# Weight low halves cut into 32 pieces in order of use, and block 1's hidden states split earlier

## The chip, the cores and the metric

One core of a Trainium2 chip runs the whole program. The engines are TensorE (PE in the profile), VectorE (DVE), ScalarE (ACT), GpSimd (POOL) and the queue of SyncE (SP), which issues the transfers. The metric is the device time of one execution in microseconds. The kernel before took 710.5 us in the median of three runs (707.18, 710.5 and 712.48).

## The reference, cut to what matters

The model is a feed-forward layer (FFN), a state-space attention layer and the same FFN again, each on a layer-normed input with a residual, over 2048 tokens of width 256:

```python
x = x + 0.5 * ffn(layernorm(x), ...)
x = x + attn(layernorm(x), ...)
x = x + 0.5 * ffn(layernorm(x), ...)

def ffn(h, W_q, keys, down_embed, up_embed, gate_w, up_w, down_w):
    queries = (h @ W_q).reshape(2, n, 64)
    routing = einsum('tnd,tdk->tnk', queries, keys)
    sx, sy = top_k(routing, 8)               # over 64 keys, both sides
    scores, pk = top_k(sx[:, :, None] + sy[:, None, :], 8)
    ew = silu(h . down_embed[indices]) * softmax(scores)
    mlp = (silu(h @ gate_w) * (h @ up_w)) @ down_w
    return mlp + ew @ up_embed[indices]
```

Only the first FFN, and of that its first block of tokens, is touched by the change.

## The kernel before, in words

**Two halves.** Matrix products of float32 quality are made from two rounded parts of each operand: a high half (ScalarE copies into the type fp32r) and a low half (what is left, by a subtraction). Each product is three matmuls: high by high, high by low, low by high (`split3`). This holds for the weights and for the hidden states `hT`.

**Blocks and units.** The 2048 tokens are four blocks of 512, indexed `i`. They are normed in the order 0, 2, 1, 3 (`NORDER`), since a query needs tokens of both sides. The FFN of a block is 12 units `u`: eight of kind F (`wg`, `wu` and `wd`, 128 hidden columns each) and four of kind E (`de`, `ue`, 128 experts each). For a unit TensorE runs `products(u)`, two units later `accumulate(u)`. Between them stand ScalarE's Silu (`hidden`, line 984 before), VectorE's product `gu` (`hidden`, line 597), ScalarE's high half (`hidden_hi`, line 990) and GpSimd's low half (`lo`, line 1290). An E unit has lines 996, 606, 1002 and 1294 for the same steps, and takes routing weights `W` that VectorE makes.

**Routing.** VectorE's `routing(i, S, part)` has parts 0 to 9: the maxima (part 0), their places and sums (part 1), ScalarE's exponential meanwhile (`scores(i, S, 2)`), the second maxima (2), softmax sums (3, 4, 5), and four parts (6 to 9) of tensors of 1024 elements a partition. GpSimd's `outer` makes four products for parts 7 and 9. For blocks 1 to 3 the routing runs beside the units of the block before. For block 0 it stands in `ffn(0)` itself, between the first units.

**The opening.** Each engine runs its own list in program order and waits on semaphores. In `ffn(0)`:

- VectorE: sums of the first two blocks (`first_sums`), `factors("even")` (a reciprocal root by small dependent steps), eight `normalized` tiles, the low half of `wq`, two constants, `transposed_lo` (low halves of `hT`) for two blocks, `factors("odd")`, and then units and routing parts in turn up to unit 5. After that `ffn_block` goes on with unit 6.
- GpSimd: constants, then the low halves of `wu`, `wg`, `wd` whole (2048 elements a partition each); of `de` and `ue` (1024 each) inside the first block, before `outer`.
- ScalarE: high halves of `wq`, `wu`, `wg` ahead of everything, of `wd`, `de`, `ue` ahead of unit 0's Silu.
- TensorE: transposes, `query(0)`, `query(1)`, then units 0 to 5 with the transposes and queries of the last two blocks (third and fourth in the order) between them, then a loop of two trips over `ffn_block`, and two more blocks with pieces of the attention's front.

A weight arrives from memory in a staging place within `work` (line 203), and its high and low halves are made from there.

Of the kernel before, what the change touches and what calls it, by code (L numbers as in the profile page):

```python
# [15 lines left out]

SEQ, DM, P = 2048, 256, 128
TILES = SEQ // P
GT = 4
# [26 lines left out]
def program(nc, A):  # L46
# [6 lines left out]
    with ctx:  # L53
# [148 lines left out]
        stage, at = {}, after_norm  # L202
        for name, t in (("wq", wq), ("wu", wu), ("wg", wg), ("wd", wd), ("de", de), ("ue", ue)):
            n = t.shape[2] * t.shape[3]
            if name == "wd":
                assert at <= after_routing
                at = after_routing
            stage[name] = work[0:t.shape[0], at:at + n]
            at += n
        assert at <= WORK["work"]  # L210
# [77 lines left out]
        SPLITS = [("wq", wq, "v"), ("wu", wu, "p"), ("wg", wg, "p"), ("wd", wd, "p"), ("de", de, "p"), ("ue", ue, "p")]  # L288
# [56 lines left out]
        def wait_split(eng, weights):  # L345

            for by, s in w_lo.items():
                eng.wait_ge(s, len([w for w in weights if w[2] == by]))
# [3 lines left out]
        def _(sync):  # L352
# [17 lines left out]
            for name in ("wq", "wu", "wg"):  # L370
                load(name)
# [10 lines left out]
            wait_split(sync, SPLITS)  # L382
# [15 lines left out]
        def _(dve):  # L398
# [252 lines left out]
            def front_early(u):  # L651
# [4 lines left out]
                elif u == NU:  # L656
                    wait_split(dve, SPLITS + SPLITS_A[:2])
# [59 lines left out]
            def ffn(L):  # L717
# [23 lines left out]
                transposed_lo(S, 2)  # L741
# [11 lines left out]
                if L == 0:  # L753
                    wait_split(dve, SPLITS)
                trips = BLOCKS - 2 if L == 0 else BLOCKS - 1
                with dve.Fori(0, trips) as i:
                    ch.enter(i, ROUTE + (GT if L == 0 else 0))
                    ffn_block(i, S, True, L)
                    ch.leave(trips)
                if L == 0:  # L760
                    ffn_block(BLOCKS - 2, S, True, L, front_early)
                    ffn_block(BLOCKS - 1, S, False, L, front_late)
                else:
                    ffn_block(BLOCKS - 1, S, False, L)
# [211 lines left out]
        def _(act):  # L976
# [64 lines left out]
            def ffn(L):  # L1041
# [26 lines left out]
                step(2, 0, S)  # L1068
                scores(0, S, 2)
                transposed_hi(2)  # L1070
                step(3, 0, S)
                query(2)
                step(4, 0, S)
                transposed_hi(3)
                query(3)
                step(5, 0, S)
                if L == 0:
                    wait_split(act, SPLITS)
                with act.Fori(0, BLOCKS - 2 if L == 0 else BLOCKS - 1) as i:
                    ffn_block(i, S, True)  # L1080
                if L == 0:
                    ffn_block(BLOCKS - 2, S, True, front_early)
                    ffn_block(BLOCKS - 1, S, False, front_late)
                else:
                    ffn_block(BLOCKS - 1, S, False)
# [195 lines left out]
        def _(pool):  # L1281
# [32 lines left out]
            def ffn_block(i, S, more, first=False, late=(), front=None, last=False):  # L1314
                for u in range(NU):
# [4 lines left out]
                    if u in late:  # L1320
                        split_lo(pool, gp, "p", SPLITS[u + 2:u + 3], u + 2)
# [524 lines left out]
```

## Time and profile before

| what | value |
|---|---|
| median of three runs | 710.5 us |
| lowest and highest | 707.18 and 712.48 us |
| the profiled execution's own time | 709.49 us |
| its span, first to last instruction | 707.7 us |
| TensorE busy | 637.1 us, 90% of the span |
| VectorE busy | 530.9 us, 75% |
| ScalarE busy | 317.0 us, 45% |
| GpSimd busy | 296.3 us, 42% |
| chain that ended last | TensorE 67%, VectorE 17%, issue 8%, ScalarE 5%, GpSimd 1% |
| mean granted clock of TensorE | 0.983 of full speed |

Times in the trace count from the first instruction. A share of busy time covers stages that have different limits, so it says little of one stage; the opening is read by the timeline. An instruction that is held up while it is already issued shows as a long one, not as idle time.

### The profile page before, as it was taken

The page shows a single profiled execution, that of the slowest core. Times are in us where ns is not written, and L with a number is a line of the kernel's source. Part 1 is how long each engine was busy: PE and PEld are TensorE (multiplying, and loading weights), DVE is VectorE, ACT ScalarE, POOL GpSimd, SP SyncE. Part 2 cuts the span into 40 slices and gives each one's busy share as a digit, 9 for nine tenths or more (in the row PEclk, how much of TensorE's full clock was granted, in tenths as well). Part 3 has the DMA queues.
Part 4 walks back from the last instruction along what each step waited for, and adds up shares of the span by engine and source line. Part 5 has one row for each costly group of instructions (what it writes and reads, how often), then busy time and mean ns, then how long its engine had stood idle before and what let it go on. Part 6 is the DMA issues. An engine that isn't in the chain of part 4 may idle for free.

```text
span 707.7 us, 11929 instructions
## 1 busy us (share of the span) xinstructions
PE 637.1 (90%) x3756; PEld 530.9 (75%) x3756; DVE 530.9 (75%) x1430; ACT 317.0 (45%) x577; POOL 296.3 (42%) x213
## 2 busy tenths in 40 slices
PE   0577999999998998898898989988889999999998
PEld 0566888988996975676666766665778989889887
DVE  4999869779986438596878869677889676586652
ACT  3454433524534434556655456553453534335322
POOL 5255573365634343333344243333035643643542
PEclk9999999999998998999999999999999999999999
DMA  9102000000000000000000000000000000000000
GB/s 341 74 1 69 0 1 1 0 0 0 2 1 1 1 0 1 1 1 0 1 0 0 0 0 0 0 0 1 1 1 1 2 31 0 19 11 0 30 0 31
DMA packets 6963, 11.06 MB, mean 16 GB/s; under 512 B 1040, under 2 KB 5904, under 8 KB 6544
## 3 DMA queue, kind: packets, MB, share of 16 engines
q1 hardware_dynamic: 6928, 10.63, 4.2%
q8 instruction: 18, 0.29, 0.2%
q14 instruction: 17, 0.14, 0.1%
HBM read 8.53 MB, written 2.10 MB: 15 GB/s over the span
## 4 chain that ended last, share of the span: by engine, by line
PE 67%; DVE 17%; issue 8%; ACT 5%; POOL 1%; SPq 1%; DVEq 0%; ACTq 0%; POOLq 0%
PE bank L1420 42%; PE bank L1566 16%; PE bank L1426 4%; PE bank L1720 3%; DVE work L802 2%; PE bank L1717 1%; DVE rs L427 1%; ACT work L1174 1%; DVE work L597 1%; DVE rs L434 1%; DVE work L585 1%; DVE stats L474 1%; SPq L354 1%; DVE equal L581 1%; DVE rs L424 1%
## 5 line engine op out<-in xcount | busy, mean ns | idle before, releaser
L1290 POOL TENSOR_TENSOR workr<-work,workr 128x512 fp32r<-128x512 f32 x64 | 99.1, 1549 | 173.3 <-ACT workr L990 173.3
L1420 PE MATMUL bank<-workr,wg 128*128 (+1 forms) x384 | 101.8, 401 | 3.4 <-DVE work L597 3.4
L1566 PEld LDWEIGHTS bank<-wd,workr 128*128 128x128 f32 x768 | 100.0, 191 | 5.1 <-POOL workr L1290 0.6
L1566 PE MATMUL bank<-wd,workr 128*128 128x256 f32 x768 | 102.7, 283 | 0.0
L1420 PE MATMUL bank<-workr,wu 128*128 (+1 forms) x384 | 99.0, 394 | 0.0
L1426 PE MATMUL bank<-cst,work 128*128 128x128 f32 (+1 forms) x368 | 57.9, 282 | 37.3 <-DVE work L479 24.9
L990 ACT ACTIVATE workr<-work 128x512 fp32r<-128x512 f32 x64 | 40.4, 631 | 107.2 <-PE bank L1566 54.8
L1420 PEld LDWEIGHTS bank<-workr,wu 128*128 128x128 f32 x384 | 73.5, 191 | 15.9
L1426 PEld LDWEIGHTS bank<-cst,work 128*128 128x128 f32 (+1 forms) x368 | 43.6, 146 | 53.7 <-issue 41.0
L1420 PEld LDWEIGHTS bank<-workr,wg 128*128 128x128 f32 x384 | 69.9, 193 | 15.9 <-DVE work L597 3.8
L597 DVE SCALAR_TENSOR_TENSOR work<-work,bank 128x512 f32<-128x512 f32 x64 | 43.7, 683 | 48.0 <-PE bank L1420 22.2
L1420 PE MATMUL bank<-workr 128*128 128x260 f32 (+3 forms) x444 | 64.6, 294 | 10.7 <-DVE workr L812 4.2
L1420 PEld LDWEIGHTS bank<-workr 128*128 128x128 f32 x444 | 57.2, 194 | 22.4 <-DVE workr L812 9.2
L802 DVE SCALAR_TENSOR_TENSOR work<-bank,small,work 128x256 f32<-128x256 f32 x120 | 57.2, 481 | 17.6 <-ACT work L1139 15.9
L1294 POOL TENSOR_TENSOR workr<-work,workr 128x512 fp32r<-128x512 f32 x31 | 41.4, 1335 | 46.3 <-ACT workr L1002 46.3
L984 ACT ACTIVATE work<-bank 128x512 f32<-128x512 f32 x64 | 38.1, 596 | 38.0 <-PE bank L1420 37.7
L1566 PEld LDWEIGHTS bank<-ue,workr 128*128 128x128 f32 x384 | 50.0, 191 | 3.1 <-issue 0.5
L1420 PE MATMUL bank<-workr,de 128*128 (+1 forms) x192 | 52.3, 407 | 0.0
L1566 PE MATMUL bank<-ue,workr 128*128 128x256 f32 x384 | 51.5, 284 | 0.1
L1372 POOL TENSOR_TENSOR adiag<-cst,work 128x1024 f32<-128x1024 f32 x16 | 30.4, 1897 | 45.5 <-DVE work L860 40.0
L1380 POOL TENSOR_TENSOR work<-work 128x512 f32<-128x512 f32 x16 | 20.6, 1286 | 65.5 <-ACT work L1181 65.5
L606 DVE SCALAR_TENSOR_TENSOR work<-work,bank 128x512 f32<-128x512 f32 x32 | 21.9, 686 | 33.9 <-ACT work L996 30.7
(151 smaller groups left out, 1159.0 us busy)
## 6 DMA issues: line engine op xcount, KB each, us to landing
x<-in_u SPq DMA_DIRECT2D x4, 512.0 KB, 6.5
out<-x SPq DMA_DIRECT2D x3, 512.0 KB, 3.0
work<-in_wu SPq DMA_DIRECT2D x1, 1024.0 KB, 5.6
work<-in_wg SPq DMA_DIRECT2D x1, 1024.0 KB, 7.6
work<-in_wd SPq DMA_DIRECT2D x1, 1024.0 KB, 11.6
work<-in_win SPq DMA_DIRECT2D x1, 640.0 KB, 3.6
work<-in_de SPq DMA_DIRECT2D x1, 512.0 KB, 10.8
work<-in_ue SPq DMA_DIRECT2D x1, 512.0 KB, 11.6
```

What stands on the lines that cost most here:

```text
L597: v.scalar_tensor_tensor(gu[:, f % 2, :], TG[:, f % 2, :], 2.0, bank[pair("F", f) + 1][:, :], ALU.mult, ALU.mult)\
L606: v.scalar_tensor_tensor(coef[:, c % 2, :], TP[:, c % 2, :], 2.0, bank[pair("E", c) + 1][:, :], ALU.mult, ALU.mult)\
L802: w = v.scalar_tensor_tensor(dst, ahead[:, BACK - TAPS + 1 + k:BACK - TAPS + 1 + k + AT], convw[:, c, k:k + 1], dst, ALU.mult, ALU.add)
L984: s.activation(TG[:, f % 2, :], bank[pair("F", f)][:, :], ACT.Silu).then_inc(S["tg"], 1)
L990: s.activation(gus[:, HI, f % 2, :], gu[:, f % 2, :], ACT.Copy).then_inc(S["guh"], 1)
L1290: gp.tensor_tensor(gus[:, LO, n % 2, :], gu[:, n % 2, :], gus[:, HI, n % 2, :].bitcast(fp32), ALU.subtract)\
L1294: gp.tensor_tensor(coefs[:, LO, n % 2, :], coef[:, n % 2, :], coefs[:, HI, n % 2, :].bitcast(fp32), ALU.subtract)\
L1372: gp.tensor_tensor(adiag[g][:, :].rearrange("p (h l) -> p h l", h=NH), tri_incl.unsqueeze(1).to_broadcast([P, NH, P]), a[:, q, g, :].unsqu ...
L1420: last = nc.tensor.matmul(out, lhsT, rhs, start=n == 0, stop=n == len(pairs) - 1)
L1426: last = nc.tensor.transpose(o, t, ident[0:n, 0:n])
L1566: last = nc.tensor.matmul(o, lhsT, rhs, start=u % NU == 0 and m == 0 and g % 2 == 0, stop=u == NU - 1 and m == 2, skip_group_check=True)
L1720: last = nc.tensor.matmul(bank[6][:, HD * h:HD * (h + 1)], Lx[:, g, h, :], xdt[:, g, HD * h:HD * (h + 1)], start=False, stop=h == NH - 1, ...
```

## The change

What it does, engine by engine:

- GpSimd's five whole subtractions become 32 of 256 elements a partition (`weights_lo`, in the order of the table `LO_AT`, by unit of block 0): 8 each of `wg`, `wu`, `wd` and 4 each of `de`, `ue`. The first starts when all eight tiles of the first two blocks are normed (a wait on `xn`).
- TensorE waits at each product and each accumulation of block 0 for its own piece (`wait_lo`), in place of one wait for all of them.
- ScalarE makes the high half of `wg` ahead of `wu`; that of `de` moves behind unit 3, that of `ue` behind unit 4. It makes block 1's high half of `hT` (`transposed_hi(2)`) ahead of the routing's exponential. Ahead of the high half of block 3's `hT` (`transposed_hi(3)`) it waits for the last piece of `wd`, since `wd` is now staged in that place.
- VectorE makes the low half of block 1 (`transposed_lo(2)`) between routing parts 0 and 1 in place of behind part 2, and puts unit 1 between the two sets of normed tiles.
- Staging places change: `wu` and `wd` in the float32 view `staged` of `workr`, the others in `work`.
- The first FFN's loops over blocks 0 and 1 on VectorE, ScalarE and TensorE are written out; the second FFN keeps its loops.
- SyncE loads `wg` ahead of `wu`, and waits for all 32 pieces before it loads the attention's weights.

```diff
+        LO_AT = {0: (("wg", 0), ("wu", 0), ("wg", 1), ("wu", 1), ("wg", 2), ("wu", 2), ("wd", 0)),
+                 1: (("wg", 3), ("wu", 3), ("wd", 1), ("wd", 2)), 2: (("wg", 4), ("wu", 4), ("wd", 3), ("wd", 4)),
...
+                 7: (("de", 2), ("ue", 1)), 8: (("de", 3), ("ue", 2)), 9: (("ue", 3),)}
@@ vector, ffn(0)
-                if L == 0:
-                    wait_split(dve, SPLITS[:3])
                 step(0, 0, S)
-                for n in (2, 3):
-                    dve.wait_ge(S["hps"], nth((n - 1) * KD))
-                    normalized(NORDER[n] * GT, xn[:, n % 2, :, :], GT, S["xn"])
+                dve.wait_ge(S["hps"], nth(KD))
+                normalized(NORDER[2] * GT, xn[:, 0, :, :], GT, S["xn"])
                 step(1, 0, S)
+                dve.wait_ge(S["hps"], nth(2 * KD))
+                normalized(NORDER[3] * GT, xn[:, 1, :, :], GT, S["xn"])
                 routing(0, S, 0)
+                transposed_lo(S, 2)
                 routing(0, S, 1)
                 step(2, 0, S)
                 routing(0, S, 2)
-                transposed_lo(S, 2)
@@ scalar, ffn(0)
-                    split_hi(SPLITS[3:])
-                    wait_split(act, SPLITS[:3])
+                    split_hi(SPLITS[3:4])
...
+                transposed_hi(2)
                 scores(0, S, 2)
-                transposed_hi(2)
                 step(3, 0, S)
                 query(2)
+                if L == 0:
+                    split_hi(SPLITS[4:5])
                 step(4, 0, S)
+                if L == 0:
+                    wait_lo(act, ("wd", FC - 1))
                 transposed_hi(3)
                 query(3)
+                if L == 0:
+                    split_hi(SPLITS[5:6])
                 step(5, 0, S)
@@ gpsimd
+            def weights_lo(pieces):
+                where = {name: (n + 1, t) for n, (name, t, _) in enumerate(SPLITS)}
+                for name, n in pieces:
+                    number, t = where[name]
+                    pool.wait_ge(w_hi, number)
+                    lo_half, hi_half = t[:, LO], t[:, HI].bitcast(fp32)
+                    whole = stage[name].rearrange("p (a b) -> p a b", b=t.shape[3])
+                    at = (slice(None), slice(None), slice(P * n, P * (n + 1))) if name in ("wg", "wu", "de") else (slice(None), n)
+                    gp.tensor_tensor(lo_half[at], whole[at], hi_half[at], ALU.subtract).then_inc(w_lo["p"], 1)
...
                     constants()
-                    split_lo(pool, gp, "p", SPLITS[:3], 0)
-                    split_lo(pool, gp, "p", SPLITS[3:4], 3)
+                    pool.wait_ge(ffn_s[0]["xn"], nth(2 * GT))
```

The first place is GpSimd's list from its constants to the first `outer` products. First the kernel before, with `wu`, `wg`, `wd`, `de` and `ue` at line 334, the units' low halves at line 1290, and `outer` at line 1302:

```order
L334 TENSOR_TENSOR wu<-work,wu 128x2048
L334 TENSOR_TENSOR wg<-work,wg 128x2048
L334 TENSOR_TENSOR wd<-work,wd 128x2048
L1290 TENSOR_TENSOR workr<-work,workr 128x512 x2
L334 TENSOR_TENSOR de<-work,de 128x1024
L1290 TENSOR_TENSOR workr<-work,workr 128x512
L334 TENSOR_TENSOR ue<-work,ue 128x1024
L1290 TENSOR_TENSOR workr<-work,workr 128x512
L1302 TENSOR_TENSOR work<-work 128x512 x2
```

The same place in the change, from the last piece that stands ahead of unit 0's low half (now line 1306) to the first `outer` (line 1318), with the pieces at line 1339:

```order
L1339 TENSOR_TENSOR wd<-staged,wd 128x256
L1306 TENSOR_TENSOR workr<-work,workr 128x512
L1339 TENSOR_TENSOR wg<-work,wg 128x2x128
L1339 TENSOR_TENSOR wu<-staged,wu 128x2x128
L1339 TENSOR_TENSOR wd<-staged,wd 128x256 x2
...
L1339 TENSOR_TENSOR wg<-work,wg 128x2x128
L1339 TENSOR_TENSOR wu<-staged,wu 128x2x128
L1339 TENSOR_TENSOR wd<-staged,wd 128x256
L1318 TENSOR_TENSOR work<-work 128x512 x2
```

Ahead of the first low half stand seven pieces where three whole weights stood; then three, four or two pieces stand between neighbouring low halves, and three between the fourth low half and the first `outer`.

The second place is ScalarE's list from unit 1's high half to unit 4's Silu. Before, line 1016 is the routing's exponential, line 1046 the high half of `hT`, line 1054 the copy of a query:

```order
L990 ACTIVATE workr<-work 128x512
L984 ACTIVATE work<-bank 128x512
L1016 ACT_TABLE_LOAD
L1016 ACTIVATE work<-work 128x352
L1046 ACTIVATE workr<-bank 128x512 x2
L990 ACTIVATE workr<-work 128x512
L984 ACT_TABLE_LOAD
L984 ACTIVATE work<-bank 128x512
L1054 ACTIVATE work<-bank 64x512 x2
L990 ACTIVATE workr<-work 128x512
L984 ACTIVATE work<-bank 128x512
```

In the change the same steps have lines 1001, 995, 1027, 1057 and 1065, and 1132 is a weight's high half:

```order
L1001 ACTIVATE workr<-work 128x512
L995 ACTIVATE work<-bank 128x512
L1057 ACTIVATE workr<-bank 128x512 x2
L1027 ACT_TABLE_LOAD
L1027 ACTIVATE work<-work 128x352
L1001 ACTIVATE workr<-work 128x512
L995 ACT_TABLE_LOAD
L995 ACTIVATE work<-bank 128x512
L1065 ACTIVATE work<-bank 64x512 x2
L1132 ACTIVATE de<-work 128x1024
L1001 ACTIVATE workr<-work 128x512
L995 ACTIVATE work<-bank 128x512
```

The two copies of `hT` went ahead of the exponential and its table, and the high half of `de` came in between a query's copy and unit 3's high half.

## Rows read from the trace of the kernel before

**Rows 1.** Windows: stretch, length; busy PE, PEld, DVE, ACT, POOL (count); clock, DMA.

```profile
40.00:60.00 20.00, 16.96 (x89) 14.59 (x90) 18.82 (x68) 9.75 (x15) 9.92 (x6) 0.91 0.01 1
60.00:80.00 20.00, 15.87 (x94) 13.72 (x92) 19.17 (x22) 5.81 (x10) 10.91 (x6) 1.00 0.20 61
100.00:120.00 20.00, 20.00 (x117) 17.69 (x116) 17.98 (x21) 5.35 (x9) 8.22 (x6) 1.00 0.00 1
```

**Rows 2.** Timeline, opening: start, duration, engine, line, operation, tiles, shape, idle before.

```profile
11.81 4.51 POOL L334 TENSOR_TENSOR wu<-work,wu 128x2048 fp32r<-128x2048 f32 x1 [1.89 <-ACT wu L1116]
13.88 2.48 DVE L458 TENSOR_SCALAR varc<-mv 128x8 f32<-128x8 f32 x1
16.28 4.50 POOL L334 TENSOR_TENSOR wg<-work,wg 128x2048 fp32r<-128x2048 f32 x1
16.39 4.42 DVE L424 TENSOR_SCALAR rs<-varc 128x8 f32<-128x8 f32 x1
23.34 2.67 DVE L479 TENSOR_SCALAR work<-x,mv,rstd 128x256 f32<-128x256 f32 x8
```

**Rows 3.** Timeline, from the last normed tile to the first query.

```profile
25.92 0.42 DVE L334 TENSOR_TENSOR wq<-work,wq 128x256 fp32r<-128x256 f32 x1
26.33 0.17 DVE L714 TENSOR_SCALAR negA<-negA 128x8 f32<-128x8 f32 x1
26.70 1.47 DVE L707 TENSOR_TENSOR workr<-bank,workr 128x512 fp32r<-128x512 f32 x2 [0.20 <-ACT workr L1046]
```

**Rows 4.** Timeline, from `wd`'s high half to unit 0's product on VectorE.

```profile
32.86 1.91 ACT L1116 ACTIVATE wd<-work 128x2048 fp32r<-128x2048 f32 x1
34.85 4.58 POOL L334 TENSOR_TENSOR wd<-work,wd 128x2048 fp32r<-128x2048 f32 x1 [14.07 <-ACT wd L1116]
34.87 4.58 DVE L434 SCALAR_TENSOR_TENSOR rs<-rs 128x8 f32<-128x8 f32 x1
36.69 1.28 ACT L984 ACT_TABLE_LOAD   x1
40.57 0.69 DVE L597 SCALAR_TENSOR_TENSOR work<-work,bank 128x512 f32<-128x512 f32 x1
```

**Rows 5.** Timeline, routing parts 7 and 8 of block 0.

```profile
67.72 1.22 DVE L581 TENSOR_TENSOR equal<-work 128x1024 f32<-128x1024 f32 x1
67.81 2.29 POOL L1290 TENSOR_TENSOR workr<-work,workr 128x512 fp32r<-128x512 f32 x1 [4.99 <-ACT workr L990]
69.05 2.13 DVE L585 TENSOR_TENSOR work<-work,equal 128x1024 f32<-128x1024 f32 x1
73.20 1.95 DVE L573 TENSOR_TENSOR equal<-equal,rankw 128x1024 f32<-128x1024 f32 x1
```

**Rows 6.** Groups: count, busy, mean ns: Silu over the span, GpSimd from 0 to 60.

```profile
L984 ACT ACTIVATE work<-bank 128x512 f32<-128x512 f32 x64 | 38.1, 596 | 38.0 <-PE bank L1420 37.7
L1290 POOL TENSOR_TENSOR workr<-work,workr 128x512 fp32r<-128x512 f32 x4 | 5.2, 1302 | 9.6 <-ACT workr L990 9.6
L334 POOL TENSOR_TENSOR de<-work,de 128x1024 fp32r<-128x1024 f32 x1 | 2.4, 2392 | 0.0
```

**Rows 7.** Timeline, VectorE: eight normed tiles, and a sum in routing part 1.

```profile
41.18 3.63 DVE L479 TENSOR_SCALAR work<-x,mv,rstd 128x256 f32<-128x256 f32 x8
48.16 1.92 DVE L511 TENSOR_TENSOR work<-sxy 128x256 f32<-128x256 f32 x1
```

**Rows 8.** Timeline, the last query of block 3.

```profile
62.77 1.27 DVE L707 TENSOR_TENSOR workr<-bank,workr 128x512 fp32r<-128x512 f32 x2
64.10 1.65 PE L1420 MATMUL bank<-workr,wq 128*128 128x512 f32 x6 [3.29 <-DVE workr L707]
```

**Rows 9.** Windows of TensorE's clock after an idle stretch (columns as in rows 1).

```profile
41.30:44.00 2.70, 2.68 (x8) 2.10 (x9) 2.70 (x6) 1.11 (x2) 1.36 (x1) 0.62 0.00 0
```

**Rows 10.** Timeline, where unit 6's product ends and unit 8 starts on TensorE.

```profile
79.47 0.69 DVE L597 SCALAR_TENSOR_TENSOR work<-work,bank 128x512 f32<-128x512 f32 x1 [0.28 <-issue]
80.22 0.66 PE L1426 MATMUL bank<-cst,work 128*128 128x128 f32 x4 [1.06 <-DVE work L597]
```

More of the change, by code:

```diff
@@ L199, in program @@
         state = sb("state", [NS, DI])
[L202 to L210, printed above, removed]
+        hT_words = 2 * KD * BT
+        staged = nc.alloc_sbuf_tensor_at("staged", [P, WORK["workr"]], fp32, offset=base)
+        coefs_at = BLOCKS * hT_words + 2 * NEXP
+        end = WORK["work"] - KD * NEXP - EC * DM
+        assert end >= used["ffn", "work"] and KD * INTER <= 4 * BT
+        stage = {"wq": work[:, after_routing - GT * NEXP:after_routing - GT * NEXP + KD * P],
+                 "wg": work[:, after_routing:after_routing + KD * INTER],
+                 "wu": staged[:, coefs_at:coefs_at + KD * INTER],
+                 "wd": staged[:, (BLOCKS - 1) * hT_words:(BLOCKS - 1) * hT_words + FC * DM],
+                 "de": work[:, end:end + KD * NEXP],
+                 "ue": work[:, end + KD * NEXP:end + KD * NEXP + EC * DM]}
         stage["win"] = work[:, 0:KD * XBC]
@@ L343, in split_lo_halves, with wait_lo, wait_lo_attention @@
                 last.then_inc(w_lo[by], 1)
-        def wait_split(eng, weights):
-            for by, s in w_lo.items():
-                eng.wait_ge(s, len([w for w in weights if w[2] == by]))
+        def wait_lo(eng, *pieces):
+            eng.wait_ge(w_lo["p"], max(LO_DONE[piece] for piece in pieces))
+        def wait_lo_attention(eng, n):
+            eng.wait_ge(w_lo["p"], len(LO_DONE) + n)
         @block.sync
@@ L753, in ffn @@
                 if L == 0:
[L754 to L760, printed above, removed]
+                    for i in range(BLOCKS - 2):
+                        ffn_block(i, S, True, L)
                     ffn_block(BLOCKS - 2, S, True, L, front_early)
@@ L1312, in constants, with ffn_block @@
                 gp.memset(state[:, :], 0.0).then_inc(prep, 1)
-            def ffn_block(i, S, more, first=False, late=(), front=None, last=False):
+            def weights_lo(pieces):
[7 more added lines that the diff above has]
+                    gp.tensor_tensor(lo_half[at], whole[at], hi_half[at], ALU.subtract).then_inc(w_lo["p"], 1)
+            def ffn_block(i, S, more, first=False, fresh=False, front=None, last=False):
                 for u in range(NU):
@@ L1484, in ffn @@
                 if L == 0:
-                    wait_split(pe, SPLITS)
-                with pe.Fori(0, BLOCKS - 2 if L == 0 else BLOCKS - 1) as i:
-                    ffn_block(i, S, True)
-                if L == 0:
+                    for i in range(BLOCKS - 2):
+                        ffn_block(i, S, True)
                     ffn_block(BLOCKS - 2, S, True, front_early)
@@ L1491, in ffn @@
                 else:
+                    with pe.Fori(0, BLOCKS - 1) as i:
+                        ffn_block(i, S, True)
                     ffn_block(BLOCKS - 1, S, False)
@@ L1558, in accumulate @@
                     lhs, w, s = coefs, ue, S["ecol"]
+                if S is ffn_s[0] and isinstance(i, int) and u + i * NU < NU:
+                    wait_lo(pe, ("wd" if kind == "F" else "ue", n))
                 if u % NU == 0:
```

38 lines of the change are left out of this document (22 added, 16 removed), and 2 rows, old and new, of the table LO_AT.

## The prediction

> **What bounds the kernel now.** I read the windows first. Between 40 and 80 us VectorE is busy 18.82 and 19.17 of 20 us, while TensorE has gaps; from 100 on TensorE is busy 20.00 of 20 [rows 1]. So the opening is set by VectorE, and what follows for the first FFN by TensorE. A time won before TensorE's first unit of the steady stretch (unit 8, at 80.22, which waited 1.06 us for VectorE [rows 10]) moves everything behind it by the same amount.
>
> Then the timeline of the opening. At 13.88 VectorE has a step on 8 elements that takes 2.48 us, and at 16.39 one of 4.42 us [rows 2]; the same size takes 0.17 us elsewhere [rows 3]. Their ends, 16.36 and 20.81, lie right behind the ends of GpSimd's two weight subtractions, 16.32 and 20.78 [rows 2]. The third one does it again: 34.85 to 39.43 on GpSimd, 34.87 to 39.45 on VectorE [rows 4]. It goes the other way too: at 67.81 GpSimd's low half takes 2.29 us where 1.30 is its time alone [rows 6], since VectorE's line 581 runs to 68.94; then VectorE's line 585 takes 2.13 where 1.22 is the time of that shape, since GpSimd holds until 70.10 [rows 5]. So the two engines take turns at something: one waits, and each gets in between two instructions of the other. GpSimd held it for 70.10 - 68.94 = 1.16 us of a low half. VectorE's operations that read PSUM are not held up: line 597 takes 0.69 both times [rows 4, 10].
>
> [...]
>
> **The start, which the change frees.** GpSimd now waits for the eighth normed tile. The two long steps fall back to 0.17 us: 2.31 + 4.25 = 6.56 us less, so normed tiles begin at 16.8 in place of 23.34. Cover for the subtractions: they move behind that point.
>
> Price of a piece of 256 elements: from 512 elements in 1302 ns and 1024 in 2392 [rows 6], 2.13 ns an element, so 1302 - 256 x 2.13 = 0.76 us. All 32 are 24.3 us, against 18.4 for the five whole ones (4.51, 4.50, 4.58 [rows 2, 4] and twice 2.39 [rows 6]): 6 us more work for GpSimd, which hides wherever nobody waits for it. For the hold I take 0.65, less by the same 0.1 as a low half's. Lower bound for the hold 0.5 (the elements alone), upper 0.76.
>
> Right behind the normed tiles, `wq`'s subtraction goes first (0.42 [rows 3]); then each of the two constants finds a piece in front of it: 2 x 0.65. The first low half of `hT`, at 26.70 before, comes at 26.70 - 6.56 + 1.4 = 21.5. TensorE's queries and unit 0 follow, 5.2 us earlier than before.
>
> Unit 0's product on VectorE, 40.57 before, waits for two things. VectorE: 40.57 less the 5.2 and less the long step of the second root chain, 4.58 - 0.17 [rows 4, 3], since seven pieces from 19.8 on end at 25.2 and no GpSimd work runs beside that chain: 31.0. ScalarE: `wd`'s high half starts at 32.86 - 5.2 = 27.7, takes 1.91, the table 1.28 [rows 4], the Silu 0.60 [rows 6]: 31.5. The high halves of `de` and `ue`, 1.8 us before, are gone from here. So unit 0's product starts at 31.5: **9.1 us earlier**.
>
> **What is given back.** From there VectorE has the same work as before. Before, it took from 41.26 (40.57 + 0.69) to 79.47 [rows 4, 10], 38.2 us. Of these 7.3 are excess in nine long instructions, the first line 479 (3.63 in place of 2.67 for eight tiles [rows 7, 2]), the last line 573 at 73.20 (1.95 for 1.22) [rows 5]; with line 511 among them (1.92 [rows 7], for the 0.42 of a like shape [rows 3]); and 0.8 is idle. That leaves 30.1 us of work. Now I set GpSimd's list against VectorE's, turn by turn, with holds of 0.65 for a piece, 1.16 for a low half and 0.95 for an outer product:
>
> - normed tiles of block 1: unit 0's low half comes between, 1.1
> - normed tiles of block 3: three pieces and unit 1's low half, one ahead of each tile, 3.1
> - unit 3's Silu behind exponential, `gu` high half and table on ScalarE, 0.9
> - routing parts 3 and 4: a piece in part, another, and unit 3's low half, 1.5
> - part 5: three pieces in part and two outer products among four short steps, 3.0
> - parts 6 and 7: unit 4's low half, 1.1
> - parts 8 and 9: a piece, an outer product, unit 5's low half and a piece of `de`, 3.0
>
> Together 13.7 us, against 8.1 before: 5.6 us given back. `transposed_lo(2)` (1.3 us) only changes its place on VectorE; as it reads PSUM no piece holds it up. Its early place lets TensorE's query of block 1 run at once; that saves VectorE nothing.
>
> New waits. ScalarE now stands at `wait_lo` for the last piece of `wd` ahead of block 3's high half. By my turns that piece is done at 54.3, the high halves at 55.5, and VectorE comes to the low half of block 3 at 57.9 (62.77 before [rows 8]). So 2.4 us of slack: cost nothing. Queued behind the wait are the query, `ue`'s high half (1.0 us), unit 4's high half and unit 5's Silu; TensorE stands at the query, idle for about 8.8 us where it is 3.29 now [rows 8]. `products(6)` and `(7)` need pieces done at 53.5 and 68.9, and come at 65 and 70: nothing. The seven pieces behind `de`'s first lie beside the units 6 to 9, where TensorE is the bound; nothing, and if they were late, `accumulate` of units 7 or 8 would be. SyncE's loads of the attention's weights start some 20 us later, 100 us before use. The written out loops: TensorE shows no gap in the loop now [rows 1], so nothing.
>
> Sum: 9.1 - 5.6 = 3.5 us. Unit 6's product at 76.0 in place of 79.47, and all behind it shifted. The profiled execution took 709.49, so it would be 706.0; it lies 1.0 below the median, 710.5, which becomes **707.0 us**. [...]
>
> **Rivals.**
> - **The turns cost little more than now.** If pieces mostly fall where VectorE is at reductions, maxima or PSUM reads, the 9.1 us stay: 701.4. For it: before, too, GpSimd was busy 9.92 and 10.91 of 20 us [rows 1] at a price of 8.1. Against it: GpSimd gets some 17 pieces more into that stretch, less one of 4.5 and two of 2.4. 0.28.
> - **Slower, by the wait for `wd`.** The piece is the last of 15 behind unit 0. It decides once it is over 2.4 us later than 54.3, and turns the sign from 5.9 late. If each of the 15 finds a VectorE instruction of 0.5 us in front of it beyond those I set, it comes at 61.8; block 3's low half then starts at 63.0, 0.2 later than before; the stalls after it, 1.4 more than now (4.9 won at that point, 3.5 at the end), and a slower clock for TensorE after 12 us idle, 1.2, give 2.8 slower: 713.3. Against it: VectorE's own waits in between let GpSimd run. 0.08.
> - **TensorE's clock.** [...] 0.14. [...]
> - **The change does not free the start**, since the long steps have another cause and the ends agree by chance: nothing won, the 1.4 of stalls behind part 5 paid, 711.9. Three ends that agree within 0.04 us speak against it. 0.04.
>
> **The numbers.** The forecast has 0.46 for itself, and the clock's case lies within its range. 1% of the median is 7.1 us, about what runs of this kernel can tell from no change. Faster by over 1% (below 703.4) takes most of the first rival: 0.25. Slower by over 1% (above 717.6) needs more than the second: 0.04. Same: 0.71. Range: from 701.4, the first rival, to 711.0, which takes in the page's hold, the clock and an error of 3 us in my turns.
>
> **What would show it.** Right: VectorE's steps behind 13.88 at 0.17 us, normed tiles at 16.8, unit 0's product near 31.5, unit 6's near 76, TensorE idle 8 us ahead of block 3's query, and long steps on VectorE beside line 1339. Wrong: unit 6's product before 72 (I priced the turns too high) or after 80, ScalarE's high half of block 3 late and VectorE idle for it (second rival), clock near 0.6 after 59 us (third), or any gap behind 80 us that is not there now.

## The result, and the profile after

The changed kernel takes 717.53 us, the median of four runs (716.36 to 718.67). The kernel before takes 709.15 us, with a fourth run beside the three shown (707.18 to 712.48). The ratio is 1.0109, with a 95% interval of 1.0074 to 1.0144: about 8 us slower, where I forecast 3.5 us faster. The profiled execution took 718.67 us with a span of 716.9 and a mean granted clock of 0.969; before it was 709.49, 707.7 and 0.983.

**The opening did get faster.** Timeline of the changed kernel, VectorE, ScalarE, GpSimd and TensorE, from the first sum over the input to unit 8 (start, duration, engine, line, operation, tiles, shape, idle before):

```profile
12.26 2.71 DVE L487 BATCH_NORM_STATS2 stats<-x 128x6 f32<-128x256 f32 x8 [12.26 <-SPq L391]
15.69 0.17 DVE L471 TENSOR_SCALAR varc<-mv 128x8 f32<-128x8 f32 x1
18.59 2.67 DVE L492 TENSOR_SCALAR work<-x,mv,rstd 128x256 f32<-128x256 f32 x8
21.35 0.84 POOL L1339 TENSOR_TENSOR wg<-work,wg 128x256 fp32r<-128x256 f32 x1 [11.32 <-DVE work L492]
21.52 0.71 DVE L725 TENSOR_SCALAR rankw<-iota 128x8 f32<-128x8 f32 x1
32.24 0.69 DVE L610 SCALAR_TENSOR_TENSOR work<-work,bank 128x512 f32<-128x512 f32 x1 [0.35 <-ACT work L995]
53.34 1.08 ACT L1057 ACTIVATE workr<-bank 128x512 fp32r<-128x512 f32 x2 [2.79 <-POOL wd L1339]
55.70 1.27 DVE L720 TENSOR_TENSOR workr<-bank,workr 128x512 fp32r<-128x512 f32 x2
57.03 2.93 PE L1446 MATMUL bank<-workr,wq 128*128 128x512 f32 x6 [6.95 <-DVE workr L720]
73.59 0.67 DVE L610 SCALAR_TENSOR_TENSOR work<-work,bank 128x512 f32<-128x512 f32 x1
74.31 0.66 PE L1452 MATMUL bank<-cst,work 128*128 128x128 f32 x4
```

The steps that took 2.48 and 4.42 us in [rows 2] take 0.17. Unit 0's product stands at 32.24 (40.57 in [rows 4]), unit 6's at 73.59 and unit 8 on TensorE at 74.31 (79.47 and 80.22 in [rows 10]). So 5.9 us are won at that point, although VectorE's first sum came 1.8 us later than before (12.26 for 10.46): it waits for SyncE, whose issue of `wd`'s load took 4.41 us in this execution.

```profile
6.23 4.41 SPq L366 DMA_DIRECT2D staged<-in_wd  x1
```

Before, the same issue took 2.66 us. It is no part of the change: in ten other profiles of this study the issue takes 2.6 to 3.0 us, in the kernels with the change's loads too, and in the eleventh, whose loads are those of before, 4.94. In a kernel told of below, with the same opening and the input in time, unit 8 stands at 73.42: 6.8 us won.

**The loss lies 270 us later**, in the attention, at a place that the diff does not touch. The waits of VectorE between 330 and 430 us (in total, times, longest) have these lines, after and before:

```profile
DVE work L492 <- issue: 10.1, 2, 5.1
```
```profile
DVE work L479 <- issue: 0.8, 2, 0.4
```

and the timeline of the changed kernel shows both of them, and TensorE behind the first:

```profile
347.80 1.09 DVE L492 TENSOR_SCALAR work<-x,mv,rstd 128x256 f32 x2 [5.06 <-issue]
349.02 1.11 PE L1452 MATMUL bank<-cst,work 128*128 128x128 f32 x4 [4.57 <-DVE work L492]
```
```profile
414.18 1.12 DVE L492 TENSOR_SCALAR work<-x,mv,rstd 128x256 f32 x2 [5.03 <-issue]
```

"issue" is time in which VectorE waited for nothing that the profile shows. What stands there is the jump back of its attention loop: a loop of three trips over pairs of groups, 287 instructions a trip, which executes its branch at 342.3 and at 408.8. The DMA part of the page has what else happens there. One queue that carries instructions, q14, has 28 packets of 8,192 bytes after and 17 before:

```profile
q14 instruction: 28, 0.23, 0.1%
```
```profile
q14 instruction: 17, 0.14, 0.1%
```

From 340 to 350 us it has three packets after, and one before, at 340.4:

```profile
q14 instruction: 3, 0.02, 0.9%
```
```profile
q14 instruction: 1, 0.01, 0.3%
```

Their starts in the trace: after, 343.4, 345.9, 348.4 at the first jump, two more in the trip (375.6, 403.1), 409.8, 412.2, 414.8 at the second, two more again (442.9, 470.4). Before, no packet of this queue starts between 340.4 and 486.7: the second and the third trip run without one, where in the changed kernel five start in each. I read this as VectorE's loop being fetched again in each trip (the first experiments test it). VectorE stands still from 342.7 to 347.8, and two of the three packets start in that time, 2.5 us apart.

**The balance**, from the start of the same matmul in both traces (before, after): the 400th at 106.1, 100.3 (5.8 us won); the 1,700th at 335.8, 328.4 (7.4 won: 0.9 more near 230 us, where the granted clock was 0.50 for 3.4 us and not for 6.8, and 0.8 near 300, at full clock in both, where TensorE idled 0.7 less); behind the first jump the 1,900th at 371.9, 369.7 (5.2 lost); behind the second the 2,300th at 448.1, 452.1 (6.2 lost); the 2,600th at 510.2, 516.7 (2.5 lost); the 2,900th at 563.8, 573.0 (2.7 lost); the last but one at 704.0, 713.2. The loop costs 11.4 us, the second feed-forward part (FFN) 5.2. The two stalls of VectorE are 10.1 of the loop's 11.4 us, where the same place had 0.8 before. Behind each of them TensorE starts at the low clock: the granted clock is 0.51 from 349 to 352 us and 0.50 from 414 to 420, and it was 1.00 at the same steps before. Its four matmuls behind the stall take 1.11 us both times, and 0.60 and 0.65 before.

The first of these last two losses is the clock at the second FFN's first queries (timeline of after, then of before):

```profile
506.52 5.49 PE L1446 MATMUL bank<-workr,wq 128*128 128x512 f32 x12 [2.90 <-DVE workr L720]
```
```profile
502.80 3.03 PE L1420 MATMUL bank<-workr,wq 128*128 128x512 f32 x12 [1.69 <-DVE workr L707]
```

and the windows over them (stretch, length; busy PE, PEld, DVE, ACT, POOL; granted clock; DMA), after and before:

```profile
506.50:512.00 5.50, 5.48 (x13) 4.34 (x14) 4.14 (x25) 1.25 (x2) 0.00 (x0) 0.50 0.01 3
```
```profile
502.80:508.00 5.20, 5.20 (x23) 4.30 (x24) 4.12 (x25) 3.08 (x5) 0.00 (x0) 1.00 0.00 0
```

The twelve queries take 5.49 us at a granted clock of 0.50 after, and 3.03 us at 1.00 before. The other loss, of 2.7 us, is the new order of VectorE's and ScalarE's steps, which the second FFN has too, and where no piece of a weight is left to subtract.

### The profile page after: what moved, and what is told of

It is laid out like the page before. It is cut to its first block, busy times and chain, and to the rows that moved or that the text cites. A ratio compares the mean times of both kernels' runs of the same rounds, so it can differ in the third digit from the quotient of the medians.

```text
span 716.9 us, 11781 instructions
## 1 busy us (share of the span) xinstructions
PE 642.2 (90%) x3756; PEld 534.7 (75%) x3756; DVE 518.4 (72%) x1430; ACT 318.6 (44%) x577; POOL 306.3 (43%) x240
## 4 chain that ended last, share of the span: by engine, by line
PE 70%; DVE 14%; issue 8%; ACT 4%; SPq 2%; POOL 1%; DVEq 0%; ACTq 0%; POOLq 0%
PE bank L1446 45%; PE bank L1591 17%; PE bank L1452 4%; PE bank L1747 3%; DVE work L813 2%; PE bank L1744 1%; DVE work L492 1%; SPq L366 1%; DVE work L610 1%; DVE workr L720 1%; ACT work L1190 1%; DVE rs L440 1%; ACT work L1155 1%; DVE work L598 1%; DVE x L885 0%
## 5 line engine op out<-in xcount | busy, mean ns | idle before, releaser
L1306 POOL TENSOR_TENSOR workr<-work,workr 128x512 fp32r<-128x512 f32 x64 | 103.9, 1624 | 165.5 <-ACT workr L1001 165.4
L1446 PE MATMUL bank<-workr,wg 128*128 128x512 f32 (+1 forms) x384 | 102.5, 403 | 0.7 <-DVE work L610 0.7
L1446 PE MATMUL bank<-workr,wu 128*128 128x512 f32 (+1 forms) x384 | 97.6, 389 | 0.0
L1446 PEld LDWEIGHTS bank<-workr 128*128 128x128 f32 x444 | 56.9, 193 | 20.9 <-issue 10.4
L1310 POOL TENSOR_TENSOR workr<-work,workr 128x512 fp32r<-128x512 f32 x31 | 41.4, 1335 | 42.6 <-ACT workr L1013 42.6
L995 ACT ACTIVATE work<-bank 128x512 f32<-128x512 f32 x64 | 38.2, 597 | 41.3 <-PE bank L1446 41.1
L1446 PE MATMUL bank<-workr,de 128*128 128x512 f32 (+1 forms) x192 | 52.3, 407 | 0.0
## 6 DMA issues: line engine op xcount, KB each, us to landing
work<-in_de SPq DMA_DIRECT2D x1, 512.0 KB, 10.1
```

Of the source, the lines that this page charges most:

```text
L995: s.activation(TG[:, f % 2, :], bank[pair("F", f)][:, :], ACT.Silu).then_inc(S["tg"], 1)
L1306: gp.tensor_tensor(gus[:, LO, n % 2, :], gu[:, n % 2, :], gus[:, HI, n % 2, :].bitcast(fp32), ALU.subtract)\
L1310: gp.tensor_tensor(coefs[:, LO, n % 2, :], coef[:, n % 2, :], coefs[:, HI, n % 2, :].bitcast(fp32), ALU.subtract)\
L1446: last = nc.tensor.matmul(out, lhsT, rhs, start=n == 0, stop=n == len(pairs) - 1)
```

## The experiments

They are told in the order of the questions. Each ratio is against the kernel before on the same chip, with its 95% interval.

**Is it the place of the loop?** In VectorE's list of instructions the attention loop starts at number 649 before and at 699 after, since the first FFN's routing is now written out for blocks 0 and 1 where a loop stood. The rival was that the written out copies cost something of their own, or that the pieces are behind it. Three kernels: the kernel before with 50 instructions more at VectorE's start, the changed kernel with 60 more, and the changed kernel with the loop back.

```
             credit(dve, "dve")
+            for _ in range(50):
+                dve.sem_inc(passed, 1)
```

> The kernel before, with 50 semaphore increments that nobody waits for at the head of VectorE's list, where it waits 10.5 us for its first data anyway. They move the attention loop of VectorE 50 places down its list, as far as the changed kernel moved it. Theory (place of the loop in the list: its jump back has to fetch its own instructions again): two stalls of 5 to 6 us at the loop's two jumps back, near 345 and 415 us, each with three transfers of the instruction queue, and a time 11 us above before, about 720. Rival (the stalls come from what the change computes or waits for, not from where the loop stands): no stall, 709 like before, within 1.

Measured: 719.72 us against 708.77, ratio 1.0162 (1.0112 to 1.0212). The kernel before, with 50 increments of a semaphore that nothing waits for, is as slow as the changed one. The first sum comes 0.5 us later, but not by the 50 steps: they end at 8.6, and the sum waits for SyncE until 10.96. Its page and its waits from 330 to 430 show the stalls. VectorE's list alone was changed, and q14 has 28 packets in place of 17, while the other queue that carries instructions, q8, has 18 as before. So q14 carries instructions of VectorE; whether it carries another engine's too was not shown. The count of q14, and the waits:

```profile
q14 instruction: 28, 0.23, 0.1%
```
```profile
DVE work L481 <- issue: 9.8, 2, 5.0
```

The changed kernel with the same lines and 60 in place of 50 (its loop then starts at 759):

> The changed kernel with 60 such increments at the head of VectorE's list, which move the attention loop on until it may begin beyond the next boundary of what is fetched at once. Theory (place of the loop): both stalls go, 717.5 - 11.4 = 706. Rival (content of the change): 717.5. A third outcome, that the boundary lies elsewhere, would give 717.5 too, and then e3 decides.

Measured: 705.63 us, ratio 0.9951 (0.993 to 0.9973). Sixty instructions more make it 11.9 us faster by the medians, 11.2 by the ratios. The stalls are gone, and 18 packets are left:

```profile
q14 instruction: 18, 0.15, 0.1%
```
```profile
340.59 0.74 DVE L494 TENSOR_SCALAR work<-x,mv,rstd 128x256 f32 x2 [0.49 <-issue]
```

The changed kernel with VectorE's loop over blocks 0 and 1 back (the loop at 647), all else as changed:

```
-                    for i in range(BLOCKS - 2):
-                        ffn_block(i, S, True, L)
+                with dve.Fori(0, trips) as i:
+                    ch.enter(i, ROUTE + (GT if L == 0 else 0))
+                    ffn_block(i, S, True, L)
+                    ch.leave(trips)
```

> The changed kernel with VectorE's loop over blocks 0 and 1 of the first FFN as a loop again; all else as changed. Its attention loop then stands 39 places earlier, within 2 places of where the kernel before has it. Theory (place): no stall at 345 and 410, 706. Rival (the stalls come from TensorE's or ScalarE's written out loops, or from the pieces): 717.5.

Measured: 705.75 us, ratio 0.9952 (0.993 to 0.9974), with the 17 packets of the kernel before, and the jump costs 0.43:

```profile
343.81 0.74 DVE L492 TENSOR_SCALAR work<-x,mv,rstd 128x256 f32 x2 [0.43 <-issue]
```

The three together show that the place of the loop in the instruction stream alone turns the change's gain of 3.4 us into its loss: the written out copies and the pieces are still there in the second. Over the whole study the loop starts at 647, 649 or 759 in ten profiles and has no stall in any; it starts at 699 or 827 in three and stalls in all. From the 1,700th matmul to the 2,300th the ten take 112.3 to 113.9 us, the three 123.7 to 124.3.

In the changed kernel the last three packets of a trip (at 348.4, 375.6 and 403.1, and again at 414.8, 442.9 and 470.4), of 8,192 bytes each, come 123 and 133 of VectorE's instructions apart: 256 for two packets in both trips, and 256 in both trips of the kernel with 50 increments. That is 128 instructions a packet, and 8,192 / 128 = 64 bytes an instruction. One more kernel asks whether the place counts in units of 128 instructions. It adds 178 increments to the kernel before, so that the loop starts at 827, 128 behind the changed kernel's:

```
-            for _ in range(50):
+            for _ in range(178):
```

> The kernel before with 178 increments at the head of VectorE's list, 128 more than e1; 128 instructions are what one transfer of 8192 bytes of the instruction queue holds at 64 bytes each. Theory (what decides is the place of the loop within such a transfer): stalls at both jumps back as in e1, 720. Rival (what decides is something once for all, such as the whole length ahead of the loop): 709 as the longer list of e2 was free of stalls.

One run, so without an interval: 724.29 us. The stalls are there at both jumps, with packets at 351.0, 353.7, 356.4 and at 418.0, 420.7, 423.1; the last three of a trip span 255 instructions in both trips. Over the whole span q14 has 29 packets, one more than the 28 with 50 increments, for 128 instructions more. The waits from 330 to 430:

```profile
DVE work L481 <- issue: 10.3, 2, 5.2
```

That fits a period of 128 instructions (649, 647 and 759 without a stall; 699 and 827, which are 128 apart, with one), but five places do not prove it; nor do they tell how much of the list stays on the chip. What I had not expected is that the 178 increments take so long that VectorE's first sum starts at 20.95. The 400th matmul comes 5.1 us later than before, and the loop costs 12.0. The last matmuls of the two profiles lie 14.8 apart (718.8 and 704.0): 5.1, 12.0, 0.3 ahead of the second FFN and 2.4 by the clock at its first queries, less 0.9 and 3.2 won near 230 and 270 us (there the granted clock was 0.50 for 6.8 us each before, for 3.4 us and not at all here), 0.8 near 300 and 0.1 elsewhere.

**Does the new order pay, and where?** From here on "new order" means the early high and low half of block 1's `hT`, on ScalarE and VectorE, and unit 1 between the two sets of normed tiles. The changed kernel with the loop back, and the old order in the second FFN only:

```
+                new = L in NEW_ORDER      # (0,): the second FFN has the old order
-                step(1, 0, S)
+                if new:
+                    step(1, 0, S)
...
-                transposed_lo(S, 2)
+                if new:
+                    transposed_lo(S, 2)
...
-                transposed_hi(2)
+                if L in NEW_ORDER:
+                    transposed_hi(2)
```

> As e3, and in the second FFN the order before: block 1's high half behind the exponential, its low half behind routing part 2, unit 1 behind both sets of normed tiles. The change moved these in both FFNs, though in the second no piece of a weight is made. Theory (the new order puts the exponential and unit 3's Silu later, the trace shows 2.4 to 2.8 us lost between unit 1 and the query of block 3): 2.5 below e3, 703.5. Rival (the second FFN lost its time to TensorE's low clock at the start alone): equal to e3 within 0.7.

Measured: 704.4 us, ratio 0.9921 (0.9894 to 0.9949). The interval overlaps the one of the new order (0.993 to 0.9974), but the profiles differ in this one place: the 2,700th matmul is at 523.4 in both, the 2,900th at 562.5 with the new order and 559.8 with the old. The row that shows it is the second FFN's query of block 3; after, then before:

```profile
538.98 2.93 PE L1446 MATMUL bank<-workr,wq 128*128 128x512 f32 x6 [4.71 <-DVE workr L720]
```
```profile
530.17 2.93 PE L1420 MATMUL bank<-workr,wq 128*128 128x512 f32 x6 [2.36 <-DVE workr L707]
```

TensorE waits 4.71 us where it waited 2.36. The two kernels of this comparison have the same two waits, 4.71 and 2.36. From the 2,700th matmul to the 2,900th all four profiles with the new order in the second FFN take 38.8 to 39.1 us, all nine with the old one 36.3 to 36.5: it costs 2.3 to 2.8 us there. The old order in both FFNs (`NEW_ORDER = ()`, all else the same):

> As e5, with the order before in the first FFN too: what is left of the change is the pieces, their place and their waits, and ScalarE's weights. Against e5, 704.4. Theory A (the new order costs the first FFN what it cost the second, 2.7 us by the profiles of e3 and e5): 701.7. Theory B (in the first FFN VectorE is busy almost throughout, the new order only moves its work): within 1 of 704.4; unit 8 on TensorE at 74.1 us, as in e3 and e5.

Measured: 705.32 us, ratio 0.993 (0.9904 to 0.9956). Matmul 190, some 8 us ahead of unit 8, is at 64.5 and not 65.6; but unit 8 stands at 73.36 against 73.43, and the 400th matmul at 100.3 against 100.2. That microsecond is given back before unit 8. So in these two the new order in the first FFN neither wins nor loses anything, with the pieces beside it; a pair further down differs. And the order alone, in the kernel before, in both FFNs:

```
-                for n in (2, 3):
-                    dve.wait_ge(S["hps"], nth((n - 1) * KD))
-                    normalized(NORDER[n] * GT, xn[:, n % 2, :, :], GT, S["xn"])
+                dve.wait_ge(S["hps"], nth(KD))
+                normalized(NORDER[2] * GT, xn[:, 0, :, :], GT, S["xn"])
...
+                transposed_lo(S, 2)
```

> The kernel before with the new order alone, in both FFNs; VectorE's loops stand where they stood. Theory: 2.5 slower from the second FFN, and in the first by A another 2.5 (713.5), by B nothing (711.3). Rival (the 2.7 between e3 and e5 are specific to the pieces): 708.8.

Measured: 712.96 us against 710.88, ratio 1.003 (1.0012 to 1.0049): slower by 2 us. The profiles lie 3.1 apart: 1.3 lost in the first FFN (the 400th matmul at 107.4 for 106.1), 0.3 ahead of the second's query of block 3 and 2.4 at it, less 0.9 won near 230 us. Without the pieces the order costs a little in the first FFN too.

**Is it the pieces, or that they wait?** The kernel before with one added wait, whole weights kept:

```
                 if L == 0:
                     constants()
+                    pool.wait_ge(ffn_s[0]["xn"], nth(2 * GT))
                     split_lo(pool, gp, "p", SPLITS[:3], 0)
```

> The kernel before, with GpSimd's whole subtractions of wu and wg behind the eighth normed tile, as the change puts its first piece. It tells what of the gain is the place and what the pieces. Theory (turns): normed tiles begin 6.5 us earlier, at 16.8, but the two constants behind wq's subtraction now wait 4.5 us each, so hT's low half comes at 29 in place of 26.7 and unit 0 some 2 later: 711. Rival (the place is all): 6 faster, 703.

Measured: 708.1 us against 710.88, ratio 0.9943 (0.9912 to 0.9974). I had a value from each theory, and it is neither. The rows show why the first cannot be told apart so simply:

```profile
21.82 4.63 POOL L334 TENSOR_TENSOR wu<-work,wu 128x2048 fp32r<-128x2048 f32 x1 [11.91 <-DVE work L479]
21.99 4.49 DVE L712 TENSOR_SCALAR rankw<-iota 128x8 f32<-128x8 f32 x1
26.59 2.48 DVE L707 TENSOR_TENSOR workr<-bank,workr 128x512 fp32r<-128x512 f32 x4
```

The whole subtraction moves its block from the root chain to the constant behind the normed tiles, as I expected, and the low half of `hT` comes at 26.59. In this execution the input was 2.3 us late (first sum at 12.73). But the second root chain, 32.40 to 35.28, now lies ahead of `wd`'s subtraction at 35.64, and not beside it: 4.4 us that I had not taken out. That one wait already wins about as much as the change with its 32 pieces and the loop in place does (0.9943 and 0.9952, intervals that overlap). Its seven runs lie in two groups, three from 703.49 to 705.76 and four from 708.1 to 708.79; the profiled one, with the late input, is of the second (708.58). So the first group may be that of the input in time, which no trace shows; how far the two kernels differ then is open.

The changed kernel, with loop and second FFN's order as before, and without the wait for the eighth normed tile:

```
-                    pool.wait_ge(ffn_s[0]["xn"], nth(2 * GT))
```

> As e5 (0.992 of before), without GpSimd's wait for the eighth normed tile, so its six first pieces start as soon as ScalarE has made the high halves, beside VectorE's first root chain. It tells whether the late place or the small size of the pieces ends the two stalls of 6.6 us. Theory (turns: a short step waits for one piece at most, 0.65, and the two constants behind the normed tiles then wait for none): about five steps of the chain wait, 3 us later at the normed tiles, 1.3 won behind them: 1.7 above e5, 0.9945 of before. Rival (any GpSimd work there costs the 6.6 us): 1.001 of before.

Measured: 705.97 us against 710.77, ratio 0.9939 (0.9906 to 0.9972); with the wait it is 0.9921 (0.9894 to 0.9949). GpSimd starts at 14.44 and the normed tiles come 2.6 us later than the 16.8 of that kernel with the wait:

```profile
14.44 0.72 POOL L1349 TENSOR_TENSOR wu<-staged,wu 128x256 fp32r<-128x256 f32 x1 [1.80 <-ACT wu L1142]
19.36 2.67 DVE L493 TENSOR_SCALAR work<-x,mv,rstd 128x256 f32<-128x256 f32 x8
```

Five steps of 0.17 us find a piece in front of them and take 0.64 to 0.73. The first matmul is 2.6 us late (20.9 for 18.3), and 1.2 us of it is left at unit 8 (74.62 for 73.43), which is near the 1.7 that I expected. By the runs the wait is worth nothing that can be told.

**Can the start itself be earlier?** In all kernels so far, but the one with 178 increments, VectorE's first sum waits for SyncE, which announces the input only after it has issued four more loads. The announcement for the first two blocks is put ahead of them, on the kernel of 704.4 us:

```
+            for n in NORDER[:2]:
+                sync.wait_ge(in_x[n], 16)
+                sync.sem_inc(x_there, 1)
             for name in ("wd", "de", "ue"):
                 load(name)
             sync.dma_start(wo[:, :, :], A["wo"]).then_inc(in_o, 16)
-            for n in NORDER:
+            for n in NORDER[2:]:
```

> As e5, with one change that is not part of the change studied: SyncE tells VectorE that the first two blocks of x are there before it issues the loads of wd, de, ue and wo, of which the load of wd holds its queue for 2.7 to 4.4 us. Theory (VectorE's start is on the chain): its first sum starts near 8.5 in place of 10.5, and unit 8 and the end follow by 2: 0.989 of before. Rival (then ScalarE's high half of wd and the Silu, with wd landing later, hold unit 0): 0.992, equal to e5.

Measured: 699.73 us against 710.77, ratio 0.9862 (0.9828 to 0.9895). The first sum starts 4.2 us earlier than in the kernel of 704.4 us (6.27 for 10.48), not 2: the second of the two loads that it needs lands at 5.8.

```profile
6.27 2.71 DVE L491 BATCH_NORM_STATS2 stats<-x 128x6 f32<-128x256 f32 x8 [6.27 <-SPq L389]
6.39 2.61 SPq L367 DMA_DIRECT2D staged<-in_wd  x1
```

The same with the old order in both FFNs:

> As e11, with the order before in both FFNs. e5 and e6 differ by 1.1 us at unit 8 and by nothing 30 us on, so equal to e11 within 0.002 of before is expected by the theory that TensorE's accumulations behind unit 8 take the difference back; a rival that the new order wins in the first FFN when it starts earlier gives it 0.002 to 0.004 more than e11.

Measured: 699.85 us, ratio 0.9851 (0.9819 to 0.9884), the same within the intervals. The profiles are not: unit 8 stands at 71.60 and not 68.47, the 400th matmul at 98.6 and not 95.4, so here the new order of the first FFN wins 3.1 us. The profiled execution was the fastest of its five there (697.25) and the second longest of its five here (701.28), and the medians differ by 0.1: whether the new order wins with the earlier start stays open. Both are the fastest of the study: by the ratios 10 us below the kernel before, 17 below the changed one.

## Why the prediction was wrong

**The step that failed** is "The written out loops: TensorE shows no gap in the loop now [rows 1], so nothing". I read it as a question on the loop that goes away. It is one on the loops that stay: what is written out moves all that stands behind it in VectorE's stream, here by 50 instructions, and so moves the attention loop from number 649 to 699. There each of its two jumps back had a stall of 5.0 to 5.1 us and each later trip five packets of q14, where before the stalls were 0.4 us and no packet came. It cost 11.4 us by the profiles, and 11.9 and 11.8 by the medians (717.53 to 705.63 and 705.75). None of my rivals was of this kind, and my rows end at 120 us; of what would show me wrong I had named any gap behind 80 us that was not there before. That is what came.

**A step left out.** I took the change as one to the first FFN only, and the part ahead of the prediction says so. The order of VectorE's and ScalarE's steps is set by a function that both use. In the second FFN it costs 2.7 us (the 2,900th matmul at 562.5 with it and 559.8 without). Reading on which calls share that function would have told it.

**The opening, step by step.** Times of the changed kernel have 1.8 us of late input in them.

- The start's stalls go: right. The root chain has 0.17 us steps; normed tiles at 18.59 are 16.8 plus the 1.8 of the late input.
- The first low half of `hT`: 21.5 plus 1.8 is 23.3, it came at 22.33. Only one constant found a piece in front of it (21.52, 0.71 us).
- Unit 0's product: 31.5 plus 1.8 is 33.3, it came at 32.24.
- The turns, 13.7 us, "5.6 us given back": **mis-sized**. From the end of unit 0's product to unit 6's it took 73.59 - 32.93 = 40.7 us, and my 30.1 of work plus 13.7 is 43.8: 3 us too many. That is by half the first rival ("cost little more than now"), which would have been 38.2. By the rows of that stretch against the same instructions elsewhere, most of the error stands in two items: part 5 lost 1.0 us (3.0 forecast), and parts 6 and 7 lost nothing to GpSimd and 0.5 to a wait for TensorE (1.1 forecast). The two outer products ran beside part 5 and held nothing up: its step of 256 elements at 53.69 (line 572) took 1.15 us beside them, as in the seven other places. The other items were near: 1.0 and 2.4 for the normed tiles (1.1 and 3.1), 1.0 for unit 3's Silu (0.9), 1.2 for parts 3 and 4 (1.5), 2.8 for parts 8 and 9 (3.0).
- The wait for `wd`: I had the piece at 54.3 and the low half of block 3 at 57.9, both with the input at its old time. It was done by 53.34 and the low half came at 55.70; in the kernel with the loop back, whose input was in time, 52.25 and 54.61. So the slack was larger than my 2.4. ScalarE waited 2.79 us and VectorE did not lose by it; TensorE idled 6.95 us (8.8 forecast).
- TensorE's clock: the third rival, a low clock behind TensorE's idle, did happen, but cost little. Six matmuls took 2.93 us where they took 1.65 in [rows 8], and the window from 40 to 60 us has 0.87 (0.91 in [rows 1]):

```profile
40.00:60.00 20.00, 12.30 (x63) 10.18 (x62) 18.53 (x62) 7.72 (x13) 12.31 (x15) 0.87 0.00 0
60.00:80.00 20.00, 20.00 (x114) 17.01 (x114) 18.93 (x41) 9.57 (x15) 17.01 (x14) 0.95 0.01 1
```

It used up the slack that I had counted on: TensorE has no idle from 57.03 to unit 8, and VectorE waits 0.53 us for it at 63.74. At unit 8 both come due together, VectorE's product ending at 74.26 and TensorE starting at 74.31, so the low clock cost at most about those 0.53 us there (an estimate from these rows). The granted clock was 0.62 after 3.4 us of idle in [rows 9], and 0.50 here from 57 to 60 us, after 6.95; at the second FFN's first queries, after 2.9 us of idle, it was 0.50 in five profiles (5.49 us for the twelve) and 1.00 in two (3.02 and 3.06).
- Two terms in the sums ahead of the result are shown by no run: the 1.2 us that the second rival has for a slower clock, and the longer hold that the range takes in. The runs showed in their place 1.28 us more for the six matmuls, of which at most about 0.53 was left at unit 8, and short steps of VectorE behind a piece that took 0.71 us here and 0.64 to 0.73 in the kernel without the wait.

With the loop in its old place the change takes 705.75 us, a gain of 3.4 us by the ratio where I forecast 3.5. That closeness is luck: it is the sum of two errors of opposite sign, about 3 us too much for the turns and 2.7 too little for the second FFN, and single executions of the kernel before lie further apart than that: 706.5 us with a mean granted clock of 0.990, 713.61 with 0.978.

The steps of the start are 0.17 us once no GpSimd subtraction lies beside them, and a single one that is blocked takes 0.71 beside a piece and 4.49 beside a whole weight. Steps of other kinds that began while GpSimd worked were not held up in the profile of before: the product of line 597, which reads PSUM, took 0.67 us at 71.11 beside an outer product that ran from 70.06 to 72.09, and 0.67 to 0.69 in all 14 such places, as in the others; the low half of `hT` (line 707) took 0.68 at 53.40; the reduction of line 575 took 1.22 at 75.19, as elsewhere; a maximum (line 504) took 0.21 at 80.98, and 0.20 to 0.23 elsewhere.

## What to carry to other kernels

Before a loop is written out or instructions are added on an engine, look at every hardware loop that stands behind it on that engine. Count the "issue" idle at its jumps and the packets of the instruction queue; if both are there, as here with 5.0 to 5.1 us and five packets a trip, a few instructions more or less ahead of it can be worth more than a whole reordering: 60 of them were worth 11 us here. Follow a moved step through every caller of the function that it stands in. And when a semaphore is announced behind DMA issues on the same queue, the issues' time is part of its latency: announcing the input ahead of four loads won 4.2 us there (0.9921 to 0.9862), and the change with the loop in place won 3.4.

## What the runs showed of the hardware

- A loop of 287 VectorE instructions runs its later trips without a packet of the instruction queue q14 in the ten profiles whose loop starts at instruction 647, 649 or 759 of the list, and with five packets of 8,192 bytes a trip in the three where it starts at 699 or 827. VectorE then idles 4.8 to 5.2 us at each jump back, and packets at the jump come 2.4 to 2.7 us apart. How much stays on the chip, and where a boundary lies, was not measured.
- SyncE's issue of one 1 MB load took 2.6 to 4.9 us where others took 0.43, and every later step of its queue waited: 4.2 us at the head of the kernel.
- Semaphore increments in a row start 0.09 us apart on VectorE: 178 of them put its first sum at 20.95 in place of 10.46. With 50 or 60 it is at 10.96 and 10.97, since it waits for SyncE until about then anyway.
- The granted clock at the second FFN's first queries is 0.50 in five profiles (the changed kernel, the one with VectorE's loop back, the one with the second FFN's old order, and the kernel before with 50 and with 178 increments) and 1.00 in the other eight. As it is low in two kernels without the change and full in some with it, no part of the change alone sets it. TensorE idles 2.9 us ahead of the queries in all five and in two of the eight, and 1.4 to 1.8 in the other six. From the 2,450th to the 2,600th matmul the five take 37.8 to 37.9 us, the kernel before 35.4. What sets it stays open.
- Likewise between the 1,300th and 1,500th matmul: 41.8 us before and after, with a granted clock of 0.86 and 0.72 from 262 to 274 us, and 38.6 to 38.7 us, at full clock there, in the kernels with 50, 60 and 178 increments. It is no effect of the increments: the first kernel with the early announcement has none and takes 38.7 us too. That is 3.1 us, with no cause that I know.
